# Pacing the row gathers of a graph attention layer against VectorE's adds

## The diff under test

`gather` gets an argument `paced`. From block 24 on (turn 6 of the loop) each chunk c first waits until VectorE has added the chunk three in front of it, in the order of chunks over all blocks: chunk 3 waits for chunk 0 of its own block, chunks 0, 1 and 2 wait for chunks 1, 2 and 3 of the block before. The walk over the blocks is written out in `gather_all` in place of `pipeline(pool, gather)`. The other engines are untouched.

```diff
+    FREE_TURNS = 6
+    LEAD = 3
...
-            def gather(third, before, prev, b, nxt, ahead, far):
-                if not exists(b) or not follows(b, 2):
-                    return
+            def gather(b, paced):
                 freed, loaded = b.n - (BUFS - 1), (b.fours + 1) * 16
                 if not b.known:
                     freed, loaded = pool.to_reg(freed), pool.to_reg(loaded)
                     pool.wait_ge(consts, 5)
                 pool.wait_ge(src_in[b.four], loaded)
+                if paced:
+                    before_this, this = b.n, b.n + 1
+                    if not b.known:
+                        before_this, this = pool.to_reg(before_this), pool.to_reg(this)
                 for c in range(NC):
                     if c % 2 == 0 and follows(b, BUFS):
 
                         pool.wait_ge(consts, 5)
                         pool.wait_ge(scaled[c // 2], freed)
+                    if paced:
+
+                        pool.wait_ge(consts, 5)
+                        pool.wait_ge(added[(c - LEAD) % NC], this if c >= LEAD else before_this)
                     for g in chunks(b)[c]:
                         pool.indirect_dma_start(got[b.four][:, g, 0:2 * D], None, table,
                                                 bass.IndirectOffsetOnAxis(ap=src_i[b.four][:, g:g + 1], axis=0))\
...
+            def gather_all():
+
+                def turn(t, k, paced):
+                    gather(at_block(t, k), paced)
+
+                for k in range(2, BUFS):
+                    turn(0, k, False)
+                with pool.Fori(1, FREE_TURNS) as t:
+                    for k in range(BUFS):
+                        turn(t, k, False)
+                with pool.Fori(FREE_TURNS, TURNS) as t:
+                    for k in range(BUFS):
+                        turn(t, k, True)
+                for k in range(TURNS * BUFS, WINDOWS):
+                    turn(0, k, True)
+
             with pool.Else():
                 pool.wait_ge(table_out, 16 * (len(STEPS) + 1))
-                pipeline(pool, gather)
+                gather_all()
```

## The program it belongs to

```
h     = x @ Watt.T + batt
score = leaky_relu(sum(h[dst] * tanh(h[src] + edge_attr), -1) / sqrt(D))
prob  = softmax of score over the edges of each dst
neigh = segment_sum(x[src] * prob, dst)
h_out = leaky_relu((x + neigh) @ W1.T + b1 + (x * neigh) @ W2.T + b2)
out   = layernorm(x + h_out)
```

## Where the time went without the edit

| | before |
|---|---|
| time, median of 3 runs (lowest to highest) | 2199.55 us (2198.39 to 2201.09) |
| the profiled execution | 2200.6 us, span 2198.9 us |
| busy: POOL (GpSimd) | 1662.7 us (76%) |
| busy: DVE (VectorE) | 1646.4 us (75%) |
| busy: ACT (ScalarE) | 1592.3 us (72%) |
| busy: PE (TensorE) | 1343.7 us (61%) |
| mean granted clock of TensorE | 0.508 of full speed |
| DMA | 296.07 MB, mean 135 GB/s |

### Its profile

One profiled execution on the slowest core, in us unless ns is written; L12 is line 12 of the kernel. 1 busy time (PEld: TensorE's weight loads), 2 busy tenths in 40 slices (PEclk: granted clock), 3 DMA queues, 4 the chain that ended last, 5 costly groups with the idle time before them and its releaser, 6 DMA issues. The chain is left out here.

```text
span 2198.9 us, 32328 instructions
## 1 busy us (share of the span) xinstructions
PE 1343.7 (61%) x6440; PEld 1088.3 (49%) x6440; DVE 1646.4 (75%) x7936; ACT 1592.3 (72%) x2794; POOL 1662.7 (76%) x1670
## 2 busy tenths in 40 slices
PE   7566656655665665566666556666655666665664
PEld 6454545544454554455455445545544554554443
DVE  3677777777777777777777777777777777777777
ACT  3777777777777777777777777777777777777774
POOL 7777777777777777777777777777777777777774
PEclk8555555555555555555555555555555555555555
DMA  7434444434444443444444344444434444443441
GB/s 278 141 122 138 137 138 136 138 119 128 139 137 137 135 136 119 131 138 137 137 134 134 120 134 138 137 137 132 138 118 133 138 138 138 134 130 121 138 132 41
DMA packets 169270, 296.07 MB, mean 135 GB/s; under 512 B 111730, under 2 KB 111942, under 8 KB 169107
## 3 DMA queue, kind: packets, MB, share of 16 engines
q1 hardware_dynamic: 114689, 185.75, 24.5%
q0 software_dynamic: 53152, 107.98, 17.6%
q10 hardware_dynamic: 1266, 0.93, 0.1%
HBM read 284.43 MB, written 10.07 MB: 134 GB/s over the span
## 5 line engine op out<-in xcount | busy, mean ns | idle before, releaser
L628 POOL DMA_INDIRECT got<-table,src_i x1631 | 1632.1, 1001 | 497.1 <-issue 492.5
L949 PE MATMUL ps_hd<-hw,hotT 128*128 128x64 f32 x3322 | 732.0, 421 | 5.1 <-ACT hotT L735 5.1
L949 PEld LDWEIGHTS ps_hd<-hw,hotT 128*128 128x128 f32 x3322 | 722.1, 333 | 5.3 <-ACT hotT L735 5.3
L994 PE MATMUL ps_acc<-parts,hot 128*128 128x195 bf16 x1661 | 328.1, 363 | 558.3 <-DVE parts L1303 558.3
L994 PEld LDWEIGHTS ps_acc<-parts,hot 128*128 128x128 bf16 x1661 | 207.9, 136 | 666.2 <-issue 477.1
L750 ACT ACTIVATE edge<-edge 128x256 f32<-128x256 f32 (+1 forms) x444 | 176.6, 398 | 469.3 <-DVE edge L1221 469.2
L724 ACT ACTIVATE off<-dst_all,node 128x1024 bf16<-128x1024 int32 x222 | 425.7, 1917 | 3.5 <-DVE node L1196 2.3
L1303 DVE TENSOR_TENSOR parts<-spare,parts 128x520 bf16<-128x520 f32 x222 | 146.6, 661 | 232.0 <-ACT parts L790 231.9
L1232 DVE CUSTOM_DVE_ANT_0 edge<-edge,ps_hd 128x64 f32<-128x64 f32 x1661 | 265.0, 216 | 8.3 <-issue 4.4
L735 ACT ACTIVATE hotT<-off,ones 128x1024 f32<-128x1024 bf16 x222 | 242.6, 1093 | 7.2
L1221 DVE TENSOR_TENSOR edge<-edge,got 128x256 f32<-128x256 f32 (+1 forms) x444 | 182.6, 411 | 85.3 <-issue 75.0
(11 more groups left out here) (137 smaller groups left out, 1541.0 us busy)
## 6 DMA issues: line engine op xcount, KB each, us to landing
dst_all<-in_dst SPq DMA_DIRECT2D x109, 960.5 KB
edge<-in_edge_attr SPq DMA_DIRECT2D x110, 480.0 KB
got<-table,src_i POOLq DMA_INDIRECT x1631
table<-hx SPq DMA_DIRECT2D x12, 512.0 KB
hw<-table SPq DMA_DIRECT2D x111, 32.0 KB
xw<-in_x SPq DMA_DIRECT2D x111, 32.0 KB
out<-y_out SPq DMA_DIRECT2D x111, 32.0 KB
x_piece<-in_x SPq DMA_DIRECT2D x3, 768.0 KB, 6.2
```

The lines of the kernel that those rows point to most:

```text
L628: pool.indirect_dma_start(got[b.four][:, g, 0:2 * D], None, table, bass.IndirectOffsetOnAxis(ap=src_i[b.four][:, g:g + 1], axis=0))\
L949: last = pe.matmul(expanded(g, c), hotT[b.two][:, g, :], hw[b.two][:, :], start=True, stop=True)
L994: last = pe.matmul(a_parts, hot[b.four][:, g, :], parts[:, g, :, :].rearrange("p a d -> p (a d)"), start=(g == 0), stop=(g == tiles(b) - 1))
```

## Forecast, written ahead of the run

The prediction took GpSimd's gathers to bound the kernel: 2199.5 us before, plus 22 us of standstill from the capped lead, plus 2 us for blocked waits and VectorE's hiccups, gave 2224 us, range 2209 to 2244.

## Timing with the edit

New time over old: 1.0072, so slower.

| | before | after |
|---|---|---|
| median, 8 runs each (lowest to highest) | 2200.89 us (2198.39 to 2202.84) | 2216.2 us (2213.76 to 2219.38) |
| ratio to before, 95% interval | | 1.0072 (1.0061 to 1.0082) |
| span of the profiled execution | 2198.9 us | 2216.3 us |
| first and last gather of table rows start | 44.3 and 2172.3 us | 45.0 and 2189.8 us |

The account below looks back on a forecast made before the run.

Parts of the forecast that it names:

- GpSimd bounds the kernel, VectorE is close behind: Whole kernel: GpSimd's 1631 gathers never pause, 19.5 us per block of 15; VectorE alone would be slightly faster.
- The lead, counted as gathers started less gathers needed: At VectorE's third add of a block: 23 gathers ahead at 600 us, 3 at 2100 us; capped to 5 or 6.
- GpSimd stands still for about 22 us: Soon after block 24, GpSimd pauses for about 17 gathers of 1.30 us, so the last gather comes 22 us later.
- VectorE then waits 0.33 us more for gathers in each block: After the cap, gathers run at 19.5 us per block and VectorE waits 0.33 us a block for them.
- The added waits hide, with 2 us for blocked waits: Added waits mostly hide behind running gathers; 2 us is added for blocked waits and VectorE's hiccups.
- The sum, 24 us: Whole kernel: 22 us of standstill plus 2 us for blocked waits and hiccups, on 2199.5 us, giving 2224 us.
- The rival named in the prediction: Held gathers fall where VectorE does not disturb them, 0.94 us instead of 1.00; about 2190 us; chance of faster 0.06.

## Afterwards

### Why the prediction was right: the lead thrown away was the loss

The main cause: GpSimd starts a gather about every 1.30 us from the first block to the last, and its last gathers are what the end waits for. VectorE consumes a little faster, out of a lead of gathers built up early. The change makes GpSimd stand still once, for 21.05 us at block 24, until that lead is down to the allowed three chunks; later the gathers take 6.8 us less in all, nothing makes up the rest, and the last gather starts at 2189.8 us instead of 2172.3 us. Evidence by experiment: with a single wait ahead of block 24, and none at any other chunk, the kernel took 2214.3 us against 2201.1 of before, 13.1 of the 15.3 us that the whole change costs. With all waits kept, but each for the chunk seven in front, it stalled 4.0 us and took 2203.2 us, not to be told from before. And with one gather in 15 left out, so that gathers were not short, pacing stalled GpSimd for 41.4 us and the time rose by 2.6 us, from 2189.1 to 2191.7.

Point by point:

- *GpSimd bounds the kernel, VectorE is close behind.* Right. One gather less in each block from block 4 on takes some 106 x 1.30 = 138 us of work from GpSimd (an estimate), yet the kernel only fell from 2201.1 to 2189.1 us: VectorE's own chain is 12 us away. By the page GpSimd is 76% busy and VectorE 75%; that GpSimd was the one in short supply was to be read from its gapless row (idle time all "issue", 0.30 us each) and from the shrinking lead.
- *The lead, counted as gathers started less gathers needed, falls from 23 at 600 us to 3 at 2100 us, and the change cuts the 23 to 5 or 6.* Right in the mechanism: 4 were left at 600 us in the kernel after, one or two fewer than forecast.
- *GpSimd stands still for about 22 us.* 21.05 us.
- *VectorE then waits 0.33 us more for gathers in each block.* Its waits for landed gathers rose from 10.3 to 38.1 us, all of it after the stall, 27.8 / 83 = 0.33 us for each of the 83 blocks from block 28 on. That the number agrees to the digit is luck. The forecast took this wait for the ground that VectorE loses, but 13.9 us of it came back at the wait for ScalarE's middle part, and VectorE's busy time rose by 6.3 us; its last add came 2193.2 - 2175.7 = 17.5 us later, 0.21 us for each of these blocks.
- *The added waits hide, with 2 us for blocked waits.* Blocked waits after the first came to 3.3 us, 2.3 of them in a second stall one block later.
- *The sum, 24 us.* Here a size was off: 15.3 us were measured, and 17.4 us between the spans of the profiled executions, of which the one of the changed kernel (2218.1 us) was 1.9 us above its median. The idle time was forecast well, 24 us for 23.6. But the sum let the gathers run on at their old 1.30 us. They became shorter, 6.8 us in all (mean 997 ns instead of 1001), and this was put at nothing. The last gather moved by 23.6 us of added idle time, less 6.8, plus a start that was 0.7 us later. The shortening is there to the tenth of a microsecond with the single wait too (1625.3 us busy in both), so it does not come from the repeated waits. With each wait seven chunks back, where the lead was hardly cut (450 gathers had started at 600 us, for 455 before), the gathers took 1631.0 us, close to the 1632.1 of before. So it goes with the thin lead.

Why a gather is shorter on a thin lead was not tested. The trace suggests that it depends on where a gather falls against VectorE's work. Gathers of over 1 us between 1190 and 1235 us in the kernel before begin during or just before one of three VectorE instructions; three of the nine, and then the VectorE instructions beside them:

```profile
1209.07 1.22 POOL L628 DMA_INDIRECT got<-table,src_i  x1 [0.30 <-issue]
1214.34 1.07 POOL L628 DMA_INDIRECT got<-table,src_i  x1 [0.30 <-issue]
...
1227.16 1.40 POOL L628 DMA_INDIRECT got<-table,src_i  x1 [0.30 <-issue]
```

```profile
1208.79 1.23 DVE L1290 TENSOR_TENSOR spare<-got,prob 128x520 f32<-128x520 f32 x2
1213.90 1.24 DVE L1297 TENSOR_TENSOR spare<-spare,parts 128x520 f32<-128x520 f32 x2
...
1227.06 1.23 DVE L1290 TENSOR_TENSOR spare<-got,prob 128x520 f32<-128x520 f32 x2
```

The other gathers of the stretch take under 1 us, nearly all of them 0.94. The third of the three instructions is L1303 (`parts<-spare,parts`). Over the whole trace of the kernel before, 376 of the 380 gathers of over 1 us begin during one of the three or at most 0.3 us ahead of it, and of the 1251 others only 97 do. The Trainium skill, "SBUF — State Buffer", section "SBUF: two separate sides", describes a pair of ports that VectorE and GpSimd share as an exclusive lock, and says that a VectorE instruction with two SBUF inputs takes it against a GpSimd instruction that reads SBUF. These rows fit that: both inputs of the three instructions lie in SBUF, and so do the indices of a gather. But the add L1221 has both inputs in SBUF too, and the gathers at 1205.32 and 1213.09 us, beside such adds, took 0.94 and 0.95 us. That the lock is what lengthens gathers, no run here shows. The rival named in the prediction, that held gathers escape VectorE and the kernel becomes faster, may be what is seen here: gathers did become shorter, but by 6.8 us against a stall of 21, so the kernel became slower and not faster.

### What to carry to other kernels

Count the work that a producer has started less what its consumer needs, at several times of the trace: a lead that shrinks to nothing at the end says that the producer is the bottleneck, even where the consumer is as busy and shows almost no wait for it. Holding back such a producer costs up to the lead that is discarded, once, however short its later waits are (here 15.3 us for a stall of 21.05); with spare capacity (here 14 gathers for 15) a longer stall cost 2.6 us at most. A cap near the lead that the kernel has anyway did no harm that could be told: one block looser it stalled 4.0 us.

### What the hardware showed that was not expected

- The semaphore waits and register loads that the change puts ahead of each chunk added next to nothing between gathers: 112 gathers after the stall that followed a wait for an add had 34.6 us of idle time before them, 0.31 us each, against 0.30 us ahead of every other.
- A gather's time on GpSimd is not constant: 0.94 us for most, up to 1.66 us for some, and the same 1631 gathers took 6.8 us less in all when GpSimd ran on a thin lead. 376 of the 380 over 1 us begin beside one of three VectorE instructions.
- Taking about 138 us of work (estimated) from the bounding engine gained 12 us: the two engines were matched to about half a per cent of the time.
